# Where an attention's context is divided by its sums: inside the attentions or in the stages behind them

## The chip, the cores and the metric

One core of a Trainium2 chip. The time is that of one execution in device microseconds; a median of several executions is given, and one further execution was taken with the hardware profiler. TensorE multiplies matrices, VectorE and ScalarE work on tiles of 128 partitions, GpSimd does the same more slowly, SyncE issues most transfers.

## What is computed

B = 8 batches of S = 512 tokens with D = 256 channels, in float32. Four layers follow one another, each added to its input after a layer norm; the change touches the first one only:

```python
qkv = x @ Wqkv_w.T + Wqkv_b                       # 16 heads of 16 channels
ctx = causal_attn(q, k, v)                        # softmax(q k^T / 4) v
q2 = conv1d(ctx, conv_w, taps=3, padding=1) + conv_b
ctx2 = causal_attn(q2, k, v)
x = x + (ctx2 @ out_w.T + out_b)
...
x = x + moe(layernorm(x)); x = x + distance_attn(layernorm(x)); x = x + moe(layernorm(x))
```

## The kernel before

**Stages.** The kernel is a row of blocks, and all engines meet at the end of each: `project_qkv` (0 to 120 us), `attention` (attn1, to 412), `convolve` (422 to 500), `attention` again (attn2, to 796), `project_out` (805 to 902), `mix_experts`, `distance_attention`, `mix_experts`. A block ends when its last engine has passed its last wait. Every engine has a queue of its own which it works through in the order written; waits are on semaphores, and a waiting instruction holds up all behind it on its engine.

**An attention** works through 32 groups (8 batches of 4 groups of 4 heads). In group i TensorE makes the scores whose exponentials ScalarE takes (L886, L778), and, two groups ahead, those whose row maxima VectorE takes (L873, L804); it turns the maxima into rows (L859) and weighs the values of group i - 1 (L915). The undivided result, with the sums of the exponentials beside it, is copied from PSUM (L773) and stored to a tensor `weighed` in device memory (L716). SyncE's step i issues, in this order: k and q of group i + 3 (two transfers each, L541, once all exponentials of the groups before i are made), the row of shifts of group i + 1 (L707), v of group i + 1 (L711), and the store of group i - 1. TensorE's step i + 1 begins with waits for the shift row of its group and for k and q of group i + 3.

**The sums.** Once in four groups GpSimd loads a batch's sums (L752), VectorE inverts them (L838), and GpSimd stores them (L755) to a tensor `inverse`. The last batch's sums are done in the next block, by SyncE and VectorE (L620, L624, L628).

**The division.** The class `Context` does it for both attentions, once as input of the convolution (`conv_in`) and once as input of the projection (`proj_in`). `load` (L615, L617) issues four transfers for a batch: the undivided context, 2 x 256 KB, and the inverse sums, 2 x 256 KB, each row of them read 16 times so that it stands on each of a head's 16 partitions. `multiply` (L635) does the two products of 128 x 512 on GpSimd, `take_hi` (L641) rounds the ratio to TensorE's short format, `take_lo` (L646) takes what rounding left. There are two sets of buffers. Batches 0 and 1 are loaded in the last two SyncE steps of an attention, multiplied at its end by GpSimd, after its other work, and rounded by VectorE (`take_early`). Batches 2 to 7 are done in the next block: SyncE loads batch b + 2 in step b, GpSimd multiplies batch b + 1 in step b, ScalarE takes `take_hi`, VectorE `take_lo`.

**The convolution** (`convolve`): 18 matmuls of 512 columns for each of two halves of a batch (L1023), ScalarE and VectorE split the result in two parts (L221, L226), and SyncE stores them as the second attention's q (L234, L236). ScalarE reuses the buffer of a half only once the store of the batch before has landed. SyncE's step is: `context.load(b + 2)`, then the two stores.

**The projection** (`project_out`): 24 matmuls per batch (L1180), VectorE adds the result to the residual `x_res` (L1152), takes the moments (L180, L185), GpSimd makes the deviation (L192, L194), VectorE normalises the batch before (L201), TensorE turns it (L145), and so on to the gate (L1045, L1062). The projection's bias is added to the residual by GpSimd, one batch ahead (`add_bias`, L1108). GpSimd's step b is: `multiply(b + 1)`, `deviation(b - 1)`, `add_bias(b + 1)`. SyncE loads the 2 MB of expert weights early in this block.

The order of SyncE's and GpSimd's work is written out by hand; no planner moves it.

Of the kernel before, what the change touches and what calls it, by code (L numbers as in the profile page):

```python
# [12 lines left out]
P = 128  # L13
# [542 lines left out]
class ContextBuffers:  # L556


    def __init__(self, spare, rounded):
        at = KT * TAPS * D  # L560
        self.w = [rounded[:, i * at:(i + 1) * at].rearrange("p (k n) -> p k n", k=KT) for i in range(2)]
        tiles = [rounded[:, a:a + S + 2] for a in range(2 * at, ROUNDED, S + 2)]
        self.c = [[tiles[4 * p + 2 * i:4 * p + 2 * i + KT] for i in range(2)] for p in range(2)]
        rows = [spare[:, a:a + S] for a in range(0, 8 * S, S)]
        self.inverse, self.ratio = [rows[0:2], rows[2:4]], [rows[4:6], rows[6:8]]
        self.sums = spare[:, 8 * S:8 * S + H * S // P]


class Context:


    EARLY = 2

    def __init__(self, sh, name, buffers, first, raw):
# [3 lines left out]
        self.s_in = [sem(f"in{p}") for p in range(2)]  # L578
        self.s_ratio, self.s_hi, self.s_lo = sem("ratio"), sem("hi"), sem("lo")
        self.s_sums, self.s_inverse, self.s_stored = sem("sums"), sem("inverse"), sem("stored")  # L580
        self.s_whi, self.s_wlo, self.s_pad = sem("whi"), sem("wlo"), sem("pad")

# [3 lines left out]
    def pad(self, pool):  # L586
# [4 lines left out]
        pool.wait_ge(self.s_pad, 4 * KT)  # L591

# [17 lines left out]
    def load(self, sp, b, p):  # L610
        if not is_early(b):
            sp.wait_ge(self.s_lo, KT * (b - 1))
        for k in range(KT):
            groups = self.sh.weighed[bass.ds(NG * b + k * (NG // KT), NG // KT)]
            sp.dma_start(self.ratio[p][k][:, :], groups[:, :, 0].rearrange("g h c t -> (g h) c t")).then_inc(self.s_in[p], 16)  # L615
            rows = self.sh.inverse[b].rearrange("(h n) t -> h (n t)", h=H)[k * (H // KT):(k + 1) * (H // KT), :]
            sp.dma_start(self.inverse[p][k][:, :], rows.unsqueeze(1).broadcast_to([H // KT, HD, S])).then_inc(self.s_in[p], 16)  # L617

    def load_last_sums(self, sp):
        sp.dma_start(self.sums[:, :], sums_of(self.sh.weighed, B - 1)).then_inc(self.s_sums, 16)  # L620

    def invert_last(self, dve):
        dve.wait_ge(self.s_sums, 16)
        dve.reciprocal(self.sums[:, :], self.sums[:, :]).then_inc(self.s_inverse, 1)  # L624

    def store_last(self, sp):
        sp.wait_ge(self.s_inverse, 1)
        sp.dma_start(self.sh.inverse[B - 1], self.sums[:, :]).then_inc(self.s_stored, 16)  # L628
        sp.wait_ge(self.s_stored, 16)

    def multiply(self, pool, b, p, half):
        pool.wait_ge(self.s_in[p], 16 * 2 * KT * (half + 1))
        for k in range(KT):
            wait_apart(pool, self.s_ratio, KT * b + k)
            pool.tensor_tensor(self.ratio[p][k][:, :], self.ratio[p][k][:, :], self.inverse[p][k][:, :],  # L635
                               ALU.mult).then_inc(self.s_ratio, 1)

    def take_hi(self, copy, eng, b, p):
        for k in range(KT):
            eng.wait_ge(self.s_ratio, KT * b + k + 1)  # L640
            copy(self.part(0, b, p, k), self.ratio[p][k][:, :]).then_inc(self.s_hi, 1)  # L641

    def take_lo(self, dve, b, p):
        for k in range(KT):
            dve.wait_ge(self.s_hi, KT * b + k + 1)
            dve.tensor_tensor(self.part(1, b, p, k), self.ratio[p][k][:, :], self.part(0, b, p, k).bitcast(F32),  # L646
# [3 lines left out]
def attention(nc, sh, name, heads, v_ones, after):  # L650
# [6 lines left out]
    with ExitStack() as ctx:  # L657
# [38 lines left out]

        def there(i, n):
# [3 lines left out]
        with nc.Block() as block:  # L701
            @block.sync
            def _(sp):
# [14 lines left out]

                heads.load(sp, 0, 2)
# [5 lines left out]
                def step(i, r, turn):  # L725
# [19 lines left out]
            def _(pool):  # L745
                def step(i, r, turn):
# [1028 lines left out]
```

## Time and profile before

| | us |
|---|---|
| median of 3 executions | 1562.03 (1559.16 to 1564.96) |
| the profiled execution | 1567.17 |
| its span in the profile | 1565.6 |
| attention 1, TensorE's end to the convolution's start | 409.65 to 422.29 |
| attention 2, TensorE's end to the projection's start | 792.94 to 805.53 |

In the profile every engine has a busy time, and every instruction a line, a start, a duration and, where the engine was idle ahead of it, what released it. PE is TensorE, PEld its weight loads, DVE VectorE, ACT ScalarE, POOL GpSimd, and SPq is the queue in which SyncE issues transfers. `a<-b` reads: written from. A transfer has an issue, which takes time of the issuing engine, and a landing, which the profile counts from the issue. DMA share is the mean busy share of the core's 16 DMA engines.

### The profile page before, as it was taken

Reading aid. Unit: us, or ns where it says so; the run is one execution under the profiler, and the core shown is the slowest. Engines: PE = TensorE matmul, PEld = TensorE weight load, DVE = VectorE, ACT = ScalarE, POOL = GpSimd, SP = SyncE. Lnnn points to the kernel's source line nnn. Section 1 sums busy time; section 2 is a strip of 40 time slices with the busy share of each in tenths; the row PEclk is TensorE's granted clock in tenths of the full one; section 3 lists DMA queues with packets and bytes.
Section 4 is the critical chain, followed back from the end, with each engine's and each line's share of the span. In section 5 each row is a group of like instructions: output and inputs, shape, how many; then the busy total and the mean of one; then the engine's idle time right before and its main releaser. Section 6 shows DMA issues by size and latency. Waiting matters only on the chain. (4 is left out here: it accounts for less than half of the span.)

```text
span 1565.6 us, 31549 instructions
## 1 busy us (share of the span) xinstructions
PE 1387.1 (89%) x10596; PEld 1029.5 (66%) x10596; DVE 982.8 (63%) x1895; ACT 766.8 (49%) x1267; POOL 198.2 (13%) x224
## 2 busy tenths in 40 slices
PE   5969999999698999999945779999799999689998
PEld 4756666666376666666534558888587778468886
DVE  5757777778223777777727855565656666454444
ACT  2323767677321566767722235555443443245554
POOL 4100000000121000000026320000122221200000
PEclk9985999999799699999976889999899999789999
DMA  8994676766277466666543100000000000000000
GB/s 285 378 376 118 155 162 152 162 151 139 94 287 253 104 164 153 154 159 153 127 149 109 38 28 1 1 0 1 4 0 1 1 0 1 1 10 19 27 27 27
DMA packets 103077, 163.06 MB, mean 104 GB/s; under 512 B 10784, under 2 KB 53408, under 8 KB 101728
## 3 DMA queue, kind: packets, MB, share of 16 engines
q1 hardware_dynamic: 102112, 161.28, 36.4%
q0 software_dynamic: 896, 0.92, 0.2%
q8 instruction: 36, 0.59, 0.2%
q14 instruction: 33, 0.27, 0.1%
HBM read 94.01 MB, written 67.63 MB: 103 GB/s over the span
## 5 line engine op out<-in xcount | busy, mean ns | idle before, releaser
L778 ACT ACTIVATE attn_probs<-bank 128x512 f32<-128x512 f32 x640 | 347.7, 597 | 213.6 <-PE bank L866 210.8
L804 DVE TENSOR_REDUCE block_max<-bank 128x4 f32<-128x512 f32 x640 | 407.5, 679 | 61.2 <-PE bank L866 60.5
L873 PE MATMUL bank<-k,q 48*128 48x512 f32 (+3 forms) x1024 | 314.9, 401 | 19.5 <-PEq L278 12.9
L886 PE MATMUL bank<-q,k 49*128 49x512 f32 (+3 forms) x1024 | 305.8, 374 | 15.8 <-ACT attn_probs L778 14.6
L1372 PE MATMUL bank<-xt_sb,ffn_w 128*128 128x512 f32 (+1 forms) x1024 | 287.7, 403 | 6.4 <-POOL rounded L1256 6.4
L1278 ACT ACTIVATE spare<-bank,ffn_bias_e,ffn_share 128x512 f32<-128x512 f32 x256 | 199.1, 780 | 190.7 <-PE bank L1372 165.5
L1316 DVE TENSOR_TENSOR spare<-spare 128x512 f32<-128x512 f32 x224 | 154.3, 691 | 176.4 <-ACT spare L1278 176.4
L1372 PEld LDWEIGHTS bank<-xt_sb,ffn_w 128*128 128x128 f32 x1024 | 195.1, 193 | 51.7 <-POOL rounded L1256 6.6
L886 PEld LDWEIGHTS bank<-q,k 49*128 49x128 f32 x1024 | 164.8, 193 | 76.3 <-ACT attn_probs L778 60.7
L866 PE MATMUL bank<-later,pick 64*128 64x128 bf16 (+2 forms) x1280 | 203.6, 244 | 0.0
L866 PE MATMUL bank<-earlier,pick 64*128 64x128 bf16 (+2 forms) x1280 | 196.6, 238 | 0.0
L873 PEld LDWEIGHTS bank<-k,q 48*128 48x128 f32 x1024 | 171.8, 199 | 26.6 <-issue 17.0
L915 PE MATMUL bank<-attn_probs,attn_v 128*32 128x512 f32 (+3 forms) x2048 | 180.3, 449 | 0.7 <-issue 0.7
L1372 PE MATMUL bank<-xt_sb,rounded 128*128 128x512 f32 (+1 forms) x512 | 162.3, 399 | 0.0
L1372 PEld LDWEIGHTS bank<-xt_sb,rounded 128*128 128x128 f32 x512 | 98.1, 192 | 22.0
L866 PEld LDWEIGHTS bank<-later,pick 64*128 64x128 bf16 x1280 | 75.3, 100 | 21.0 <-issue 3.8
L1023 PE MATMUL bank<-rounded 128*128 128x512 f32 x288 | 70.7, 405 | 17.5 <-PEq L701 12.6
L866 PEld LDWEIGHTS bank<-earlier,pick 64*128 64x128 bf16 x1280 | 72.5, 98 | 16.0 <-issue 1.5
L915 PEld LDWEIGHTS bank<-attn_probs,attn_v 128*32 128x32 f32 x2048 | 47.8, 109 | 51.9 <-issue 34.8
L1023 PEld LDWEIGHTS bank<-rounded 128*128 128x128 f32 x288 | 55.2, 194 | 33.0 <-issue 19.7
L1504 ACT ACTIVATE spare<-spare,dist_k_norm 128x512 f32<-128x512 f32 x32 | 23.0, 717 | 91.4 <-DVE spare L1575 91.4
L752 POOL DMA_DIRECT2D attn_sums<-weighed x14 | 7.7, 550 | 435.1 <-DMA weighed<-attn_raw 435.1
(148 smaller groups left out, 1614.5 us busy)
## 6 DMA issues: line engine op xcount, KB each, us to landing
k<-k_parts SPq DMA_DIRECT2D x128, 192.0 KB, 3.6
q<-q_parts SPq DMA_DIRECT2D x128, 192.0 KB, 4.3
attn_v<-v_ones SPq DMA_DIRECT2D x64, 256.0 KB, 3.7
weighed<-attn_raw SPq DMA_DIRECT2D x64, 256.0 KB, 2.0
q_parts<-qkv_out_parts SPq DMA_DIRECT2D x16, 512.0 KB, 5.9
k_parts<-qkv_out_parts SPq DMA_DIRECT2D x16, 512.0 KB, 5.3
v_ones<-qkv_v SPq DMA_DIRECT2D x8, 1024.0 KB, 7.0
spare<-weighed SPq DMA_DIRECT2D x32, 256.0 KB
```

Source lines behind the costliest of these rows:

```text
L752: pool.dma_start(sums[:, :], sums_of(sh.weighed, turn - 1)).then_inc(s_sums, 16)
L778: act.activation(probs[r % 2][:, u, :], exp_bank[bank_of(u)][:, :], ACT.Exp, scale=SCALE).then_inc(s_exp_read, 1)
L804: dve.tensor_reduce(out, blocks, AX.X, ALU.max).then_inc(s_max_read, 1)
L866: return pe.matmul(out, sh.pick[at:at + TILE, half, :], mask, start=False, stop=last, skip_group_check=True)
L873: pe.matmul(max_bank[bank_of(u)][:, c:c + w], q[r][at:at + ROWS, h, qt * P:(qt + 1) * P], k[r][at:at + ROWS, h, 0:w], start=(c == 0), stop ...
L886: pe.matmul(exp_bank[bank_of(u)][:, c:c + w], k[r][at:at + ROWS + 1, h, kt * P:(kt + 1) * P], q[r][at:at + ROWS + 1, h, kt * P:S], start=( ...
L915: mm = pe.matmul(pv_bank[32 * h:32 * (h + 1), kt * P:S], v[r][:, kt, 32 * h:32 * (h + 1)], probs[r % 2][:, u, c:c + S - kt * P], start=(kt ...
L1023: mm = pe.matmul(out.banks[u][:, :], wp[wi][:, k, at:at + P], c[p][xi][k][:, t:t + S], start=(t == 0 and i == 0 and k == 0), stop=(t == TA ...
L1278: act.activation((acc[p][m] if e == 0 else relu[m])[:, :], unit_bank[(KT * e + m) % 4][:, :], ACT.Relu, scale=share[:, e:e + 1], bias=bias ...
L1316: dve.tensor_tensor(acc[p][m][:, :], acc[p][m][:, :], relu[m][:, :], ALU.add).then_inc(s_acc, 1)
L1372: mm = pe.matmul(unit_bank[u % 4][:, :], wp[wi][:, k, e, m * P:(m + 1) * P], sh.xt[:, xi, k, bass.ds(S * b, S)], start=(i == 0 and k == 0) ...
L1504: act.activation(probs[:, t, :], probs[:, t, :], ACT.Exp, bias=k_norm[p][:, t:t + 1]).then_inc(s_kernel, 1)
```

## The change

The products of batches 0 to 5 move into the attentions. SyncE loads batch b in the step after its inverse sums are stored (group 4b + 8, behind the group's own store), and GpSimd multiplies it in the next step (group 4b + 9). The ratios of all eight batches get places of their own in `spare`; there is one set of buffers for the inverse sums, in the place of later expert weights, so each load waits until the products of the batch before are done. The convolution and the projection divide only batches 6 and 7, and do it first: `load_rest` on SyncE stands ahead of everything else in its queue, `multiply_rest` on GpSimd too. The expert weights are loaded once all products are done. The bias of the projection is loaded at the start of the second attention and added there to the residual, one block of 128 tokens in each of GpSimd's 32 steps. Rounding of batches 0 and 1 stays at the end of the attentions, that of the others in the next blocks.

```diff
 class ContextBuffers:
...
-        rows = [spare[:, a:a + S] for a in range(0, 8 * S, S)]
-        self.inverse, self.ratio = [rows[0:2], rows[2:4]], [rows[4:6], rows[6:8]]
-        self.sums = spare[:, 8 * S:8 * S + H * S // P]
+        self.spare = spare
+        self.inverse = [experts[:, k, 2:4, :].rearrange("p e d -> p (e d)") for k in range(KT)]
+        self.sums, self.bias = experts[:, 0, 4, 0:H * S // P], experts[:, 1, 4, :]
...
 class Context:
...
+    def load_bias(self, sp):
+        if self.bias is not None:
+            sp.dma_start(self.bias_row, self.bias.unsqueeze(0).broadcast_to([P, D])).then_inc(self.s_bias, 16)
...
+    def add_bias(self, pool, i):
+
+        if self.bias is not None:
+            tokens = self.sh.x[:, bass.ds(i, 1), :]
+            pool.tensor_tensor(tokens, tokens, self.bias_row.unsqueeze(1), ALU.add).then_inc(self.s_biased, 1)
...
-    def load(self, sp, b, p):
-        if not is_early(b):
-            sp.wait_ge(self.s_lo, KT * (b - 1))
+    def load(self, sp, b):
+
+        sp.wait_ge(self.s_ratio, KT * b + 1)
...
+    def load_rest(self, sp):
+
+        sp.dma_start(self.sums, sums_of(self.sh.weighed, B - 1)).then_inc(self.s_sums, 16)
+        self.load(sp, B - 2)
+        sp.wait_ge(self.s_inverse, 1)
+        sp.dma_start(self.sh.inverse[B - 1], self.sums).then_inc(self.s_stored, 16)
+        sp.wait_ge(self.s_stored, 16)
+        self.load(sp, B - 1)
...
+    def multiply(self, pool, b):
+        wait_apart(pool, self.s_in, 16 * 2 * KT * (b + 1))
         for k in range(KT):
...
+            pool.tensor_tensor(self.ratio(b, k), self.ratio(b, k), self.inverse[k], ALU.mult).then_inc(self.s_ratio, 1)
+
+    def multiply_rest(self, pool):
+        for b in range(self.DIVIDED, B):
+            self.multiply(pool, b)
...
 def attention(nc, sh, name, heads, v_ones, after):
...
+        def divides(i, r, after):
+
+            return r == after and not (isinstance(i, int) and i < 2 * RING)
...
+                after.load_bias(sp)
                 heads.load(sp, 0, 2)
...
-                    if isinstance(i, int) and i >= GROUPS - after.EARLY:
-                        b = i - (GROUPS - after.EARLY)
-                        sp.wait_ge(s_inverse_out, 16 * (b + 1))
-                        after.load(sp, b, b)
-                each_group(sp, step, head=1)
+                    if divides(i, r, 0):
+                        sp.wait_ge(s_inverse_out, 16 * (turn - 1))
+                        after.load(sp, turn - 2)
+                each_group(sp, step, *BY_BATCH)
...
+                    after.add_bias(pool, i)
+                    if divides(i, r, 1):
+                        after.multiply(pool, turn - 2)
+                pool.sem_inc(after.s_ratio, 1)
+                after.pad(pool)
+                after.wait_bias(pool)
                 each_group(pool, step, *BY_BATCH)
-                after.pad(pool)
-                for b in range(after.EARLY):
-                    after.multiply(pool, b, b, 0)
...
 def convolve(nc, sh, context, bias, heads):
...
-                context.load_last_sums(sp)
-                context.store_last(sp)
-
-                def step(b, p, half, first, last):
-                    if not is_late(b):
-                        context.load(sp, b + 2, p)
+                context.load_rest(sp)
+
+                def step(b, p, half, first, last):
                     for u in range(KT):
                         out.store(sp, b, u)
...
 def project_out(nc, sh, context, gate_b, experts):
...
+                context.load_rest(sp)
                 sp.wait_ge(s_wlo, 1)
+                sp.wait_ge(context.s_ratio, KT * B + 1)
                 sp.dma_start(sh.experts[:, :, :, :], experts.rearrange("(k p) e n -> p k e n", p=P)).then_inc(sh.s_experts, 16)
...
-                def step(b, p, half, first, last):
-                    if not first and not last:
-                        context.multiply(pool, b + 1, 1 - p, half + p)
-                    if not first:
-                        ln.deviation(pool, b - 1)
-                    if not last:
-                        add_bias(b + 1)
-                add_bias(0)
-                each_batch(pool, step, head=2)
-                ln.deviation(pool, B - 1)
+                context.multiply_rest(pool)
+                for b in range(B):
+                    ln.deviation(pool, b)
```

## Rows read from the trace of the kernel before

**Rows 1.** The page, busy time per engine over the span
```profile
PE 1387.1 (89%) x10596; PEld 1029.5 (66%) x10596; DVE 982.8 (63%) x1895; ACT 766.8 (49%) x1267; POOL 198.2 (13%) x224
```

**Rows 2.** Waits of TensorE, 200 to 380 us: total, times, longest
```profile
PE bank L886 <- ACT attn_probs L778: 4.7, 16, 0.3
```

**Rows 3.** Timeline, end of attention 1: start, us, engine, line, [idle before]
```profile
407.59 0.59 SPq L615 DMA_DIRECT2D spare<-weighed  x1
...
410.37 0.34 SPq L716 DMA_DIRECT2D weighed<-attn_raw  x1
...
417.31 2.84 POOL L635 TENSOR_TENSOR spare<-spare 128x512 f32<-128x512 f32 x2 [5.57 <-DMA spare<-inverse]
...
420.53 1.29 DVE L646 TENSOR_TENSOR rounded<-spare,rounded 128x512 fp32r<-128x512 f32 x2
...
422.29 2.05 PE L1023 MATMUL bank<-rounded 128*128 128x512 f32 x4 [12.64 <-PEq L701]
```

**Rows 4.** Timeline, end of attention 2
```profile
793.66 0.37 SPq L716 DMA_DIRECT2D weighed<-attn_raw  x1
...
805.53 4.64 PE L1180 MATMUL bank<-rounded 128*128 128x256 f32 x24 [12.59 <-PEq L701]
```

**Rows 5.** Timeline of TensorE, convolution, first and last of six batches
```profile
442.12 8.56 PE L1023 MATMUL bank<-rounded 128*128 128x512 f32 x36 [0.84 <-DVE rounded L646]
...
489.11 8.68 PE L1023 MATMUL bank<-rounded 128*128 128x512 f32 x36 [0.36 <-DVE rounded L646]
```

**Rows 6.** Timeline of VectorE, projection
```profile
872.03 0.68 DVE L1152 TENSOR_TENSOR x_res<-bank,x_res 128x512 f32 x1
...
877.85 3.45 DVE L201 TENSOR_SCALAR proj_ln_tokens<-x_res,proj_ln_mv,proj_ln_rstd 128x256 f32<-128x256 f32 x4 [0.16 <-POOL proj_ln_rstd L194]
881.21 0.68 DVE L1152 TENSOR_TENSOR x_res<-bank,x_res 128x512 f32<-128x512 f32 x1
...
886.48 1.38 DVE L201 TENSOR_SCALAR proj_ln_tokens<-x_res,proj_ln_mv,proj_ln_rstd 128x256 f32<-128x256 f32 x4
```

**Rows 7.** The page, DMA issues: count, size, us to landing
```profile
weighed<-attn_raw SPq DMA_DIRECT2D x64, 256.0 KB, 2.0
```

**Rows 8.** Timeline, start of the convolution
```profile
427.88 0.62 SPq L615 DMA_DIRECT2D spare<-weighed  x1
...
430.48 0.46 SPq L234 DMA_DIRECT2D q_parts<-conv_out_parts  x1
...
439.31 0.69 ACT L221 ACTIVATE conv_out_parts<-bank,conv_bias 128x512 fp32r<-128x512 f32 x1 [5.71 <-DMA q_parts<-conv_out_parts]
```

**Rows 9.** Timeline, start of the projection
```profile
825.44 2.67 POOL L635 TENSOR_TENSOR spare<-spare 128x512 f32<-128x512 f32 x2 [11.38 <-DMA spare<-inverse]
...
829.47 2.43 DVE L201 TENSOR_SCALAR proj_ln_tokens<-x_res,proj_ln_mv,proj_ln_rstd 128x256 f32<-128x256 f32 x1 [13.20 <-POOL proj_ln_rstd L194]
```

**Rows 10.** Groups by line, GpSimd: total, mean ns, idle before
```profile
L1108 POOL TENSOR_TENSOR x_res<-x_res,proj_bias 128x1024 f32<-128x1024 f32 (+1 forms) x8 | 19.0, 2386 | 5.8 <-DMA gate_b_sb<-gate_b 5.8
```

**Rows 11.** Timeline of SyncE's queue, one group of attention 1
```profile
298.39 1.39 SPq L541 DMA_DIRECT2D k<-k_parts  x2
299.88 1.22 SPq L541 DMA_DIRECT2D q<-q_parts  x2
301.21 0.59 SPq L707 DMA_DIRECT2D q<-shift_rows  x1
```

**Rows 12.** Timeline of TensorE, start of the next group
```profile
306.78 0.50 PE L886 MATMUL bank<-q,k 49*128 49x512 f32 x1 [0.29 <-ACT attn_probs L778]
```

**Rows 13.** Tile q, 296 to 308 us
```profile
DMA to landing us min/median/max: 4.2/4.4/4.6
```

**Rows 14.** Stretches; last three columns: granted clock, DMA share, GB/s
```profile
299.30:305.10 5.80, 5.80 (x81) 3.44 (x78) 4.27 (x8) 3.59 (x8) 0.00 (x0) 1.00 0.93 181
400.60:406.60 6.00, 5.86 (x56) 2.70 (x48) 0.00 (x0) 3.67 (x9) 0.00 (x0) 0.81 0.46 163
422.30:426.40 4.10, 4.10 (x10) 3.23 (x11) 0.55 (x1) 0.00 (x0) 0.00 (x0) 0.50 0.08 12
```

More of the change, by code:

```diff
@@ L556, with __init__ @@
 class ContextBuffers:
-    def __init__(self, spare, rounded):
+    def __init__(self, spare, rounded, experts):
         at = KT * TAPS * D
@@ L563, in __init__, with ratio @@
         self.c = [[tiles[4 * p + 2 * i:4 * p + 2 * i + KT] for i in range(2)] for p in range(2)]
-        rows = [spare[:, a:a + S] for a in range(0, 8 * S, S)]
-        self.inverse, self.ratio = [rows[0:2], rows[2:4]], [rows[4:6], rows[6:8]]
-        self.sums = spare[:, 8 * S:8 * S + H * S // P]
+        self.spare = spare
+        self.inverse = [experts[:, k, 2:4, :].rearrange("p e d -> p (e d)") for k in range(KT)]
+        self.sums, self.bias = experts[:, 0, 4, 0:H * S // P], experts[:, 1, 4, :]
+    def ratio(self, b, k):
+        return self.spare[:, bass.ds(KT * S * b + S * k, S)]
 class Context:
     EARLY = 2
-    def __init__(self, sh, name, buffers, first, raw):
+    DIVIDED = B - 2
+    def __init__(self, sh, name, buffers, first, raw, bias=None):
         sem = lambda n: sh.semaphore(f"{name}_{n}")
@@ L577, in __init__ @@
         self.sums, self.inverse, self.ratio = buffers.sums, buffers.inverse, buffers.ratio
-        self.s_in = [sem(f"in{p}") for p in range(2)]
-        self.s_ratio, self.s_hi, self.s_lo = sem("ratio"), sem("hi"), sem("lo")
+        self.bias, self.bias_row = bias, buffers.bias
+        self.s_in, self.s_ratio, self.s_hi, self.s_lo = sem("in"), sem("ratio"), sem("hi"), sem("lo")
         self.s_sums, self.s_inverse, self.s_stored = sem("sums"), sem("inverse"), sem("stored")
         self.s_whi, self.s_wlo, self.s_pad = sem("whi"), sem("wlo"), sem("pad")
+        self.s_bias, self.s_biased = sem("bias"), sem("biased")
     def part(self, i, b, p, k):
@@ L622, in invert_last @@
     def invert_last(self, dve):
         dve.wait_ge(self.s_sums, 16)
[L624 to L632, printed above, removed]
+        dve.reciprocal(self.sums, self.sums).then_inc(self.s_inverse, 1)
@@ L1078, in project_out @@
         wp, c = context.w, context.c
-        bias_row = sb("bias", [P, D])
         s_const, s_whi, s_wlo = sem("const"), sem("whi"), sem("wlo")
-        s_biased, s_made, s_added = sem("biased"), sem("made"), sem("added")
+        s_made, s_added = sem("made"), sem("added")
         bank = sh.psum[2:4]
@@ L1088, in _ @@
             def _(sp):
[L1089 removed]
                 sp.dma_start(sh.gate_b[:, :], gate_b).then_inc(s_const, 16)
[L1091 to L1092 removed]
+                context.load_rest(sp)
                 sp.wait_ge(s_wlo, 1)
+                sp.wait_ge(context.s_ratio, KT * B + 1)
                 sp.dma_start(sh.experts[:, :, :, :], experts.rearrange("(k p) e n -> p k e n", p=P)).then_inc(sh.s_experts, 16)
[L1096 to L1099 removed]
             @block.gpsimd
             def _(pool):
[L1103 to L1119 removed]
+                context.multiply_rest(pool)
+                for b in range(B):
+                    ln.deviation(pool, b)
             @block.scalar
@@ L1145, in step @@
                 def step(b, p, half, first, last):
-                    dve.wait_ge(s_biased, b + 1)
                     for i in range(2):
```

43 lines of the change are left out of this document (13 added, 30 removed).

## The prediction, made before the changed kernel was built

> **What bounds the kernel now.** I read the busy shares first: TensorE is busy 89% of the span [rows 1]. The page's chain of waits covers only the last stage, which the change does not touch, so I read each touched stage by its own timeline. In both attentions TensorE runs without a pause worth naming: between 200 and 380 us it waits 4.7 us in all, every time for ScalarE's exponentials [rows 2]. Transfers, VectorE and GpSimd are hidden there, but transfers with little to spare (below). At the seams it is otherwise. After the first attention's last matmul TensorE stands idle 12.64 us, after the second's 12.59 us, and the last work before it starts again is the batch products on GpSimd and their rounding on VectorE [rows 3, 4]. In the convolution TensorE needs 8.6 us a batch and gets one done every 9.3 (six from 442.12 to 489.11 + 8.68 = 497.8) [rows 5]. In the projection VectorE sets the pace: in one batch, from one residual add to the same one of the next batch, 9.18 us pass [rows 6].
>
> **The seams.** The products of batches 0 and 1 leave the end of each attention. What is late next is the store of the last group, which GpSimd waits for as before. It is issued at 410.37 and 793.66; such a store lands 2.0 us after its issue [rows 7], and the next stage begins about 0.5 us after the last wait (rounding ends at 421.82, TensorE starts at 422.29) [rows 3]. So the stages start at about 412.9 in place of 422.29, and 796.2 in place of 805.53: **-9.4 and -9.3 us**. VectorE rounds batches 0 and 1 earlier, behind the weights, and has nothing else to do then.
>
> **The convolution.** Its only remaining loads (batches 6 and 7) now stand in SyncE's queue ahead of every output store. Batch 7's load waits until both products of batch 6 are done, because one inverse buffer is left. From the first issue of a batch's load to its product being done 9.7 + 2.8 us pass [rows 3]: load 6 is issued 0.8 us into the stage, its products end at 13.3, and load 7 is issued from 13.4. The first output store stands behind it. Before, from the issue of a load at 427.88, with the first store behind it, to the ACTIVATE that waited for this store (batch 1, same buffer) 11.43 us passed, and 2.8 more to TensorE's batch 2 [rows 5, 8]. So batch 2 starts at 13.4 + 11.4 + 2.8 = 27.6 us; before it was 442.12 - 422.29 = 19.8. That is +7.8. TensorE is idle for some 8 us then, so it restarts at the lower of its two clocks, 1.2 GHz. At this stage's start, after 12.64 us of idling, the granted clock was 0.50 for 4.1 us [rows 14]: +2.0. Afterwards nothing but stores moves and TensorE is the limit: from 442.12 to 497.8 it was idle 4.3 us between batches beside six times 8.57 (the first and the last of six) [rows 5], which goes. Sum of the convolution: 7.8 + 2.0 - 4.3 = **+5.5 us**.
>
> **The projection.** GpSimd now does both last batches' products before the first deviation. Load 7 is issued at 13.4 us as above; its products end near 25.9 and the first normalise starts at 27.3 us (before: 829.47 - 805.53 = 23.9; there too it stood behind two products, which ended at 828.11, 1.4 us ahead) [rows 9]. What follows is faster. While GpSimd adds the bias, the four normalise instructions take 3.45 us together; with GpSimd idle they take 1.38 [rows 6]. The add and the products are gone, so a batch costs VectorE 9.18 - 2.07 - 0.1 = 7.0 us. Normalise 6 comes at 27.3 + 6 x 7.0 = 69.3 us; before, it came at 886.48 - 805.53 = 80.95. From there the tail is unchanged. That is **-11.6 us**. The expert weights' load moves behind the last product, to about 26 us; it is wanted by the next stage, some 60 us later, so nothing. The bias load and its wait at attention 2's start: 0.35 us of SyncE, taken as nothing.
>
> The Trainium skill, "SBUF — State Buffer", section "Who interferes with whom", says that VectorE's tensor_scalar between SBUF operands and GpSimd lock each other out, and that an instruction with one SBUF input outside such modes is free. The row pair 3.45 and 1.38 agrees with the first half.
>
> **GpSimd in the attentions.** It gets 12 products in each attention, 1.4 us each [rows 3], and 32 bias adds in the second, a quarter of 2.4 us each [rows 10]. It was nearly idle there and nobody waits for it within a group. VectorE's maxima read PSUM; that they are slowed beside GpSimd no row shows, the nearest (the residual add from PSUM) takes 0.68 us in every batch [rows 6]. I take nothing; the far end is 2.7 us per batch less the 1.8 us that VectorE is idle per group, 12 times: +11.
>
> **The loads in the attentions.** This is the term that decides. SyncE issues four transfers (1 MB) for one batch right after a group's store, ahead of the next group's k and q. They occur 6 times in each attention; after the last no k and q follow, so 10 count. What is the slack? In a group SyncE issues k at 298.39, q at 299.88 and 300.5, the shift row at 301.21; q lands 4.4 us after issue, so near 304.9, and TensorE's next group, which waits for them in its first instruction, starts at 306.78 [rows 11 to 13]. Slack: 1.9 us. Then (a) SyncE's issues take 2.6 us [rows 8], which alone brings q 0.7 us too late. (b) The transfer itself: the tail's load ran from 400.6 to 406.6 with a DMA share of 0.46 and 163 GB/s [rows 14]. So 1 MB keeps about half of the engines full for 6.2 us and the rest idle. k, q and v of a group fill all 16 to 0.93 for 5.8 us [rows 14]. On the busy half the order is: the group's store until about 1.2 us (counted from k's old issue), the load until 7.4, on its slowest engine 8.4 (the product began 9.7 us after the first issue [rows 3]), then k and q. These are 768 KB of 1 MB, so 4.3 us of the 5.8 when all 16 engines carry them; on the late half alone I put them between 2 and 4. They land between 10 and 13 us, and are wanted at 8.4. That is a stop of 1.6 to 4.6 us; I take the middle, 3.1. That engines work in order of issue is what the convolution shows: its store behind a load took 8.8 us from issue to its user [rows 8], twice what q needs. (c) The clock: in the tail, where TensorE was busy 5.86 of 6.0 us after gaps of under 1 us, the granted clock was 0.81 on the mean, so half for 2.3 us [rows 14], which costs 1.1. A stop of 3 us will do that more often than not: 1.0 each. Sum: 10 x 4.1 = **+41 us**.
>
> The Trainium skill, "DMA: Bandwidth & Descriptors", section "Why a DMA increments its semaphore by 16 and not by 1", says that a transfer is spread over the largest number of engines up to 16 that divides the outermost dimension of both sides, and on the lowest-numbered ones. Here that is 8, and the share of 0.46 agrees. It speaks against the change: by it all four transfers of a load sit on the same 8 engines, and the shift row, with 2, sits on two of those. By it the sum is mine; spread over 16 engines, a load would hold each 3.1 us and the stop would be under 1 us.
>
> **Sum.** -9.4 + 5.5 - 9.3 - 11.6 = -24.8 us without the stops, +41 with them: **+16 us**. The profiled execution took 1567.2 us (span 1565.6), 5.1 above the median of 1562.0; the change would make it 1583, and the median 1578.
>
> **Rivals.**
> A (0.50), forecast: 1578 us; its own range 1563 to 1593, by stops of 1.6 to 4.6 us. It turns at 2.5 us lost per load: below that the change gains.
> B (0.18), only SyncE's issue counts, since k and q overtake or finish fast on the idle half: 0.7 us each, +7 - 25 = -18, 1544 us. For it: the mean DMA share in an attention leaves room. Against: all engines must finish before the semaphore is full.
> C (0.17), the other side: no stop at all; k and q land within the 1.9 us of slack. Then the seams and the projection decide: 1537 us. It needs load transfers that do not queue ahead of k and q.
> D (0.15), the stop is 4.6 us, with the clock falling each time (1.7, between the 1.1 and the 2.0 above): 63 - 25 = +38, 1600 us.
>
> **How the numbers follow.** The likeliest is A. The range 1536 to 1602 takes in A, B, C at its value and most of D; the term left open for the maxima (+11) and the spread of each case lie beyond either end. What a measurement of this kernel can tell from no change is about 0.5%, 8 us. Slower: nearly all of A above 1570 and D, 0.55. Faster: C and most of B, 0.30. Same: the rest, 0.15.
>
> **What would show it.** In the attentions of the changed kernel: TensorE's first score matmul of one group in four shows an idle time of 2 to 5 us released by k's or q's DMA, ten times; if the waits still name only ScalarE, A is wrong. TensorE's idle at both seams is near 3.5 us. In the convolution batch 2 starts 27 us in, after a gap of 8. In the projection the first normalise comes at 27 us and then one every 7. If VectorE's maxima get longer than 0.68 us, the GpSimd term was not nothing.

## The result: 1644 us in place of 1562, and where the time went

| | before | after |
|---|---|---|
| median of four runs | 1561.8 us | 1644.1 us (1636.5 to 1649.8) |
| ratio | 1 | 1.052 (95% interval 1.047 to 1.057) |
| profiled execution | 1567.2, span 1565.6 | 1636.5, span 1634.7 |
| TensorE busy | 1387.1 us (89%) | 1415.2 us (87%) |
| attention 1, first to last matmul | 114.0 to 409.65: 295.6 | 113.7 to 465.2: 351.5 |
| attention 2 | 500.8 to 792.9: 292.1 | 550.9 to 889.3: 338.4 |

The change is 5% slower, and both attentions carry it. TensorE does the same 10596 matmuls and is busy 28 us longer with them. The page of the kernel after, its first row and q's row among the DMA issues (its median landing, 4.6 us, hides that one group in four is late):

```profile
PE 1415.2 (87%) x10596; PEld 1038.7 (64%) x10596; DVE 970.0 (59%) x1895; ACT 767.2 (47%) x1267; POOL 200.3 (12%) x248
...
q<-q_parts SPq DMA_DIRECT2D x128, 192.0 KB, 4.6
```

What TensorE waited for over the whole span (total, times, longest). Before, such a list named ScalarE alone between 200 and 380 us [rows 2]:

```profile
PE bank L916 <- DMA q<-q_parts: 39.2, 6, 7.2
PE bank L916 <- DMA q<-shift_rows: 29.4, 6, 7.8
...
PE bank L1047 <- DVE rounded L669: 6.8, 1, 6.8
PE bank L1047 <- PEq L728: 4.6, 1, 4.6
PE bank L1182 <- PEq L728: 4.6, 1, 4.6
```

Twelve stops at the first score matmul of a group, one for each batch loaded in an attention, 68.6 us in all. Ten of them last 5.6 to 7.8 us, the last one of each attention 1.85 and 1.0. The last three lines are the new gap in the convolution and the two seams, 4.6 us in place of 12.6 [rows 3, 4].

The first of the stops in SyncE's queue (start, duration, line, transfer). L635 and L637 are the load's four issues:

```profile
205.38 0.62 SPq L738 DMA_DIRECT2D attn_v<-v_ones  x1
209.68 0.35 SPq L743 DMA_DIRECT2D weighed<-attn_raw  x1
210.42 0.74 SPq L635 DMA_DIRECT2D spare<-weighed  x1
211.37 0.66 SPq L637 DMA_DIRECT2D experts<-inverse  x1
212.29 0.66 SPq L635 DMA_DIRECT2D spare<-weighed  x1
213.14 0.63 SPq L637 DMA_DIRECT2D experts<-inverse  x1
214.07 1.42 SPq L541 DMA_DIRECT2D k<-k_parts  x2
215.58 1.22 SPq L541 DMA_DIRECT2D q<-q_parts  x2
216.91 0.61 SPq L734 DMA_DIRECT2D q<-shift_rows  x1
```

and in windows (start:end, length, busy time of PE, PEld, DVE, ACT, POOL, granted clock, DMA share, GB/s), with the matmul that ends the stop:

```profile
212.00:214.00 2.00, 2.00 (x28) 1.31 (x21) 1.30 (x3) 0.78 (x3) 0.53 (x1) 1.00 0.52 139
214.00:216.00 2.00, 2.00 (x33) 1.27 (x30) 1.38 (x4) 1.01 (x3) 0.00 (x0) 1.00 0.54 155
216.00:218.00 2.00, 2.00 (x31) 1.11 (x28) 1.88 (x3) 2.00 (x4) 0.00 (x0) 1.00 0.98 263
218.00:220.00 2.00, 0.02 (x2) 0.00 (x0) 0.91 (x2) 0.65 (x2) 0.00 (x0) 1.00 1.07 234
...
222.00:224.00 2.00, 0.00 (x0) 0.00 (x0) 0.00 (x0) 0.00 (x0) 1.48 (x2) 0.66 1.09 333
224.00:226.00 2.00, 1.98 (x15) 1.61 (x16) 0.69 (x1) 0.67 (x2) 0.00 (x0) 0.50 0.75 208
```
```profile
224.02 0.79 PE L916 MATMUL bank<-q,k 49*128 49x512 f32 x1 [6.00 <-DMA q<-shift_rows]
```

While the load is alone (212 to 216) the engines are half busy. k comes 3.7 us late out of SyncE (214.07, where 210.3 followed the store), and then meets engines that are full until 224. TensorE stands from 218.0 to 224.0; the granted clock falls while it stands (0.66 in the last 2 us), and it goes on at 0.50, the 1.2 GHz level. How long q's two transfers of 215.58 take from their issue to their landing (tile q, 214 to 218 us; 4.2 to 4.6 before [rows 13]):

```profile
DMA to landing us min/median/max: 6.5/6.8/7.2
```

The attentions as two stretches, same columns:

```profile
113.70:465.30 351.60, 308.06 (x3360) 188.43 (x3360) 226.16 (x407) 192.34 (x351) 23.29 (x34) 0.85 0.55 141
550.90:889.30 338.40, 294.85 (x3360) 182.97 (x3360) 225.38 (x403) 191.64 (x351) 45.77 (x66) 0.88 0.56 142
```

Outside the attentions the change gained, about as forecast. Convolution and projection:

```profile
469.85 19.42 PE L1047 MATMUL bank<-rounded 128*128 128x512 f32 x72 [4.64 <-PEq L728]
...
496.09 2.49 PE L1047 MATMUL bank<-rounded 128*128 128x512 f32 x5 [6.82 <-DVE rounded L669]
```
```profile
919.09 1.38 DVE L201 TENSOR_SCALAR proj_ln_tokens<-x_res,proj_ln_mv,proj_ln_rstd 128x256 f32<-128x256 f32 x4 [16.98 <-POOL proj_ln_rstd L194]
926.11 1.37 DVE L201 TENSOR_SCALAR proj_ln_tokens<-x_res,proj_ln_mv,proj_ln_rstd 128x256 f32 x4
932.88 1.37 DVE L201 TENSOR_SCALAR proj_ln_tokens<-x_res,proj_ln_mv,proj_ln_rstd 128x256 f32 x4
```

| stage (profiled executions) | forecast | measured |
|---|---|---|
| seams | -9.4, -9.3 | -8.0, -8.0 |
| convolution, to attention 2's first matmul | +5.5 | 78.5 to 81.1: +2.5 |
| projection, first matmul to the next stage's first | -11.6 | 100.65 to 84.1: -16.6 |
| the two attentions | +41 | +55.8 and +46.2: **+102** |
| the stages behind and before | 0 | -3 |

The sum is 69 us, the difference of the two spans.

### The profile page after: what moved, and what is told of

It is laid out like the page before. It is cut to its first block and busy times, and to the rows that moved or that the text cites. A ratio compares the mean times of both kernels' runs of the same rounds, so it can differ in the third digit from the quotient of the medians.

```text
span 1634.7 us, 31410 instructions
## 1 busy us (share of the span) xinstructions
PE 1415.2 (87%) x10596; PEld 1038.7 (64%) x10596; DVE 970.0 (59%) x1895; ACT 767.2 (47%) x1267; POOL 200.3 (12%) x248
## 5 line engine op out<-in xcount | busy, mean ns | idle before, releaser
L916 PE MATMUL bank<-q,k 49*128 49x512 f32 (+3 forms) x1024 | 319.4, 391 | 83.3 <-DMA q<-q_parts 39.2
L903 PE MATMUL bank<-k,q 48*128 48x512 f32 (+3 forms) x1024 | 330.5, 416 | 18.6 <-PEq L278 12.3
L916 PEld LDWEIGHTS bank<-q,k 49*128 49x128 f32 x1024 | 174.5, 204 | 145.6 <-issue 77.2
L896 PE MATMUL bank<-later,pick 64*128 64x128 bf16 (+2 forms) x1280 | 210.0, 250 | 0.0
L896 PE MATMUL bank<-earlier,pick 64*128 64x128 bf16 (+2 forms) x1280 | 204.6, 247 | 0.0
L903 PEld LDWEIGHTS bank<-k,q 48*128 48x128 f32 x1024 | 180.0, 208 | 26.0 <-issue 16.3
L945 PE MATMUL bank<-attn_probs,attn_v 128*32 128x512 f32 (+3 forms) x2048 | 195.4, 481 | 0.3 <-issue 0.3
L845 DVE CAST shift_rows<-bank 16x128 fp32r<-16x128 f32 x64 | 17.8, 279 | 77.1 <-PE bank L889 77.1
```

What stands on the lines that cost most here:

```text
L845: dve.tensor_copy(shift_rows[r % 2][:, :], shift_bank[0:GH * TT, 0:P]).then_inc(s_shift_rows, 1)
L896: return pe.matmul(out, sh.pick[at:at + TILE, half, :], mask, start=False, stop=last, skip_group_check=True)
L903: pe.matmul(max_bank[bank_of(u)][:, c:c + w], q[r][at:at + ROWS, h, qt * P:(qt + 1) * P], k[r][at:at + ROWS, h, 0:w], start=(c == 0), stop ...
L916: pe.matmul(exp_bank[bank_of(u)][:, c:c + w], k[r][at:at + ROWS + 1, h, kt * P:(kt + 1) * P], q[r][at:at + ROWS + 1, h, kt * P:S], start=( ...
L945: mm = pe.matmul(pv_bank[32 * h:32 * (h + 1), kt * P:S], v[r][:, kt, 32 * h:32 * (h + 1)], probs[r % 2][:, u, c:c + S - kt * P], start=(kt ...
```

## The experiments

Theories: **(1)** the load's bytes hold half of the DMA engines while k, q and the shift row need them; **(2)** SyncE's time for the four issues makes k and q late; **(3)** GpSimd's products and additions slow the rest; **(4)** the bytes count alone, however spread over engines and time. All edits are to the kernel after. "Attentions" is the sum of both stretches, "stops" what TensorE waits for DMAs at the first score matmul. Each ratio is to executions of the kernel before made beside the run (medians 1559.7 to 1564.4 us). Five runs are probes that leave out or change part of the division and are of no other use: no load, products of one column, small transfers, and the two with plain rows.

| run | median us | ratio to before (95%) | attentions | stops |
|---|---|---|---|---|
| after | 1644.1 | 1.052 (1.047 to 1.057) | 690.0 | 68.6 |
| no load, no product | 1533.9 | 0.980 (0.977 to 0.984) | 587.3 | 0 |
| products of one column | 1638.0 | 1.046 (1.042 to 1.050) | 692.4 | 71.8 |
| small transfers | 1557.6 | 0.995 (0.993 to 0.998) | 608.8 | 13.1 |
| plain rows, 16 engines | 1585.3 | 1.015 (1.008 to 1.023) | 633.8 | 24.5 |
| ahead of the store | 1581.0 | 1.013 (1.010 to 1.017) | 632.7 | 22.7 |
| plain rows and ahead | 1534.8 | 0.984 (0.981 to 0.988) | 584.3 | 0 |
| GpSimd's queue | 1626.4 | 1.041 (1.038 to 1.044) | 684.7 | 64.3 |
| quarters | 1558.9 | 0.999 (0.997 to 1.001) | 616.4 | 19.6 |
| quarters ahead | 1536.9 | 0.985 (0.982 to 0.988) | 588.4 | 0 |
| convolution's order | 1633.4 | 1.046 (1.043 to 1.050) | 693.2 | 72.0 |
| quarters ahead, that order | 1530.5 | 0.979 (0.976 to 0.982) | 584.5 | 0 |

**No load, no product.**

```diff
-                    if divides(i, r, 0):
-                        sp.wait_ge(s_inverse_out, 16 * (turn - 1))
-                        after.load(sp, turn - 2)
...
-                        after.multiply(pool, turn - 2)
+                        pool.sem_inc(after.s_ratio, KT)
+                        pool.sem_inc(after.s_in, 16 * 2 * KT)
...
+                after.fill(pool)
```

> The changed kernel without any load and without any product inside the attentions (the six batches' context isn't read, a memset of GpSimd stands in its place, so their division and their context are left out); the bias additions and everything outside the attentions stay. Theory 1 (the load's transfers stand ahead of the next group's k, q and shift row on half of the DMA engines): all twelve stops of TensorE, 5.6 to 7.8 us each, go, the attentions come back to 295.6 and 292.1 us from 351.5 and 338.4, and the time is 1644 - 102 = 1542 us. Theory 2 (only SyncE's own time for the four issues, 3.7 us): the same 1542, since the issues go too. Theory 3 (GpSimd's work in the attentions costs it, products and additions): the first attention comes back, the second stays above 300 us for its additions, 1550 or more. Above 1550 with no stops left would mean that the seams or the last two batches cost more than read.

```profile
114.00:408.80 294.80, 284.66 (x3360) 179.59 (x3360) 225.10 (x407) 191.13 (x351) 15.20 (x23) 0.94 0.60 146
495.40:787.90 292.50, 282.52 (x3360) 178.53 (x3360) 223.49 (x403) 191.01 (x351) 37.65 (x55) 0.95 0.60 143
```

These windows are the two attentions. Without loads both are back at the times of before, the second one with its 32 additions (GpSimd busy 37.65 us in place of 15.20). So the additions cost nothing, and loads with their products cost 102.7 us: 690.0 - 587.3. Of this TensorE's busy time, for the same 3360 matmuls, is 308.06 + 294.85 - 284.66 - 282.52 = 35.7 us (the clock), and idle time the other 67. The median came out 8 us below the 1542 expected. The profiled spans, 1634.7 and 1535.3, differ by 99.4 as expected; the median of after lies 7.5 us above its profiled time.

**Products of one column.**

```diff
-            pool.tensor_tensor(self.ratio(b, k), self.ratio(b, k), self.inverse[k], ALU.mult).then_inc(self.s_ratio, 1)
+            part = self.ratio(b, k)[:, 0:columns]
+            pool.tensor_tensor(part, part, self.inverse[k][:, 0:columns], ALU.mult).then_inc(self.s_ratio, 1)
...
```

> The changed kernel with the products of the six batches one column wide (so those batches are left undivided): all loads stay, GpSimd's two products of 1.24 us become next to nothing. Theories 1 and 2: 1644 us, no change, the twelve stops stay at 6.6 us. Theory 3 (GpSimd's products slow VectorE's or TensorE's way): 5 us or more per batch are gone, 1640 - 12 x 2.5 = 1610 or less.

1638.0 us, its interval overlapping that of after; 71.8 us of stops remain. The products are not the cause, and by the run before neither are the additions: theory 3 falls.

**Small transfers.**

```diff
-            sp.dma_start(self.ratio(b, k), groups[:, :, 0].rearrange("g h c t -> (g h) c t")).then_inc(self.s_in, 16)
+            n = H // KT * rows_each
+            sp.dma_start(self.ratio(b, k)[0:n, :],
+                         groups[:, :, 0].rearrange("g h c t -> (g h) c t")[:, 0:rows_each]).then_inc(self.s_in, 16)
...
```

> The changed kernel with the same four issues on SyncE at the same place, but each transfer of 8 rows of 2 KB in place of 128 (so the six batches' context is left out, products over 8 partitions): the issues are kept, the bytes are gone. Theory 2 (SyncE's 3.7 us of issues ahead of the next shift row, k and q): no change, near 1644 us, stops of 6 us and more stay. Theory 1 (the bytes ahead in the queue): stops shrink to what 3.7 us of issue leaves over a slack of 1.9 us, at most 1.8 us each and mostly none, so 1542 to 1565 us.

```profile
213.27 0.35 SPq L640 DMA_DIRECT2D spare<-weighed  x1
...
214.82 0.28 SPq L643 DMA_DIRECT2D experts<-inverse  x1
215.38 1.41 SPq L541 DMA_DIRECT2D k<-k_parts  x2
...
222.29 0.49 PE L925 MATMUL bank<-q,k 49*128 49x512 f32 x1 [1.40 <-DMA q<-q_parts]
```

These are rows of SyncE's queue and of TensorE around the first load. A transfer of 8 rows is issued in 0.35 us, the one of 128 in after in 0.74, so this run keeps 2.1 us of the 3.65 us delay, not all of it. A delay of 2.1 gives a stop of 1.4 us. **The slack is 0.7 us, where I had read 1.9.** Theory 2 has a part: 21.5 of the 102.7 us in the attentions at 2.1 us of issues, and more at 3.7.

**Plain rows, 16 engines.**

```diff
+            if plain:
+                for tile, n in ((self.ratio(b, k), 0), (self.inverse[k], 1)):
+                    rows = self.sh.weighed[NG * b + k * (NG // KT) + n].rearrange("h n c t -> (h n c) t")
+                    sp.dma_start(tile, rows).then_inc(self.s_in, 16)
+                continue
...
```

> The changed kernel with each of the four transfers of a load inside the attentions reading 128 rows that lie one behind the other in HBM (rows of the same batch that aren't the right ones, so six batches are divided wrongly): same issues, same place, same 256 KB each, but spread over all 16 DMA engines in place of 8. Theory 1 (a queue of 7.5 us on one half of the engines): the load is over in about 3.7 us on each engine, the stops fall from 6.6 us by about 3.7 us to some 3 us, and the time to 1644 - 12 x (3.7 to 5) = 1584 to 1600 us. Theory 4 (the bytes alone count, however spread, because the engines together are the limit): no change, 1635 to 1650 us. Theory 2: no change.

```profile
214.00:216.00 2.00, 2.00 (x27) 1.28 (x19) 1.25 (x3) 0.77 (x3) 0.53 (x1) 1.00 0.93 310
216.00:218.00 2.00, 2.00 (x33) 1.27 (x30) 1.42 (x3) 1.00 (x3) 0.00 (x0) 1.00 0.93 307
```

With the load alone in the queue the engines are now busy to 0.93 and move 310 GB/s; after had 0.54 and 155. The stops fall from 68.6 us to 24.5, the time to 1585. The same bytes at the same place: theory 4 falls in the half that says "however spread". But the issues aren't the same, as the text ahead of the run has it. SyncE's queue around the first load:

```profile
211.72 0.35 SPq L748 DMA_DIRECT2D weighed<-attn_raw  x1
212.46 0.37 SPq L638 DMA_DIRECT2D spare<-weighed  x1
...
214.77 1.41 SPq L541 DMA_DIRECT2D k<-k_parts  x2
216.27 1.22 SPq L541 DMA_DIRECT2D q<-q_parts  x2
```

A transfer of 128 rows that lie one behind the other is issued in 0.37 us, not 0.74, so k comes 1.3 us earlier than in after. The edit changes two things at once; the table at the end of this section parts them.

**Ahead of the store.**

```diff
+                    if divides(i, r, 0):
+                        sp.wait_ge(s_inverse_out, 16 * (turn - 1))
+                        after.load(sp, turn - 2)
                     if not is_first(i):
                         store_weighed(i - 1, r + 1)
-                    if divides(i, r, 0):
-                        sp.wait_ge(s_inverse_out, 16 * (turn - 1))
-                        after.load(sp, turn - 2)
```

> The changed kernel with the four transfers of a load issued one place earlier on SyncE: behind the group's load of v and before the store of the previous group's context, for which SyncE waits 4.3 us (205.38 + 0.6 to 209.68) with its DMA queue empty from 208.5. Nothing is left out. Theory 1 (bytes of the load ahead of k, q and the shift row on half of the engines): the load starts behind v's packets, about 2 us before it did, and part of the issues falls into SyncE's idle time; every stop is shorter by 2 to 4 us (2.5 to 4.5 us left of 6.6), the time 1644 - 12 x (2 to 4 and as much as 1 of clock) = 1584 to 1620 us. If only the number of bytes ahead of k and q counted, wherever they stand: no change. If only the issue time counted: at least the 24 us that the run with small transfers kept, so 1620 us.

```profile
PE bank L916 <- DMA q<-shift_rows: 11.6, 5, 2.7
PE bank L916 <- DMA q<-q_parts: 11.1, 5, 2.7
```

Three moved lines take 57 us off the attentions and 63 off the median: no stop is over 2.7 us (TensorE's waits). The issues now fill the 4.3 us in which SyncE waits for the store's data, and k is issued within 0.2 us of its time.

**Plain rows and ahead** (both edits).

> The changed kernel with both single edits on whole loads: all four transfers issued ahead of the group's store, and read from 128 rows that lie one behind the other in HBM, so over 16 engines (rows of the same batch that aren't the right ones: six batches are divided wrongly). If a stop is the load's time on the engines less what the place and a slack of some 2 us hide: 6.6 - 4.3 (early alone) - 4.4 (16 engines alone) is below nothing, no stop over 0.5 us remains, and the time is 1534 to 1542 us. If both edits take away the same part of the stop: 1575 to 1580 us, as each alone.

1534.8 us, no stop, attentions at 584.3. Had both edits taken away the same part of the stop, 23 us of stops would have stayed.

**GpSimd's queue.**

```diff
+                    if divides(i, r, 0):
+                        pool.wait_ge(s_inverse_out, 16 * (turn - 1))
+                        after.load(pool, turn - 2, after.s_soft)
...
```

> The changed kernel with the loads inside the attentions issued by GpSimd in its own queue in place of SyncE's, at GpSimd's step of the same group; same bytes, same 8 engines, but no longer ahead of k, q and the shift row in SyncE's queue and none of SyncE's time. Theory 1 as order in one queue: the engines take the two queues' packets by turns, k and q are late by half of the load's time at most: stops of 1 to 3 us, 1555 to 1590 us. If it is the engines' bytes whatever the queue: stops stay near 6 us less the 2 us that SyncE's issues cost, about 1610 us. GpSimd's issues may last some microseconds each; the additions behind them wait, for which nobody waits.

```profile
198.00:200.00 2.00, 2.00 (x28) 1.48 (x29) 1.74 (x4) 1.12 (x3) 0.04 (x1) 1.00 0.95 283
200.00:202.00 2.00, 2.00 (x36) 1.45 (x28) 1.38 (x3) 1.01 (x3) 0.00 (x0) 1.00 0.97 209
202.00:204.00 2.00, 1.58 (x24) 0.70 (x22) 1.72 (x4) 2.00 (x5) 0.00 (x0) 1.00 1.05 238
204.00:206.00 2.00, 0.00 (x0) 0.00 (x0) 0.63 (x2) 0.22 (x1) 0.00 (x0) 1.00 1.06 188
```

A miss: 1626, above both numbers I gave. With none of SyncE's time used and another queue, TensorE still stops for 4.3 to 7.1 us, twelve times (two of them, 9.4 us, stand in the list of waits without a DMA's name). The engines are full for the 8 us in which k (issued 195.9) and q (197.8) have to pass (windows at the first load). q lands 8.4 to 9.3 us after its issue, where after had 6.5 to 7.2. So standing ahead in SyncE's ring isn't the point, as theory 1 first had it; time on the engines is. The load is released by the landing of the inverse sums and issued from 195.64 on, beside the group's store (195.26) and k: queue and place in time both differ from the run before. Whether this queue would do well at that run's place, I didn't try.

**Quarters.**

```diff
-                    if divides(i, r, 0):
-                        sp.wait_ge(s_inverse_out, 16 * (turn - 1))
-                        after.load(sp, turn - 2)
+                    if divides(i, r, r):
+                        after.load_part(sp, turn - 2, r, s_inverse_out)
...
```

> The changed kernel with one of a load's four transfers in each of the four groups of a batch (the context's halves in groups 0 and 1, the reciprocals' in groups 2 and 3, products in group 3), each behind the group's store as before; all bytes and all issues stay, nothing is left out. Theory 1 with a slack: one transfer of 256 KB takes 7.5 / 4 = 1.9 us of 8 engines and 0.9 us of SyncE, and the slack of a group is about 2 us (what TensorE stood of the load's 8 us was 6.6), so a stop is 0 to 1 us and mostly 0: 1534 (the time without any load) to 1560 us, and 1545 most likely. Rival (total: every byte of the loads costs what it costs, so four small stops make one large one): 48 stops of 1.6 us, no change from 1644. Rival (each issue on SyncE costs 0.5 us as in the run with small transfers, 24 us for 48): 1558 us or more.

1558.9 us, in the range but 14 above the value I took; 30 small stops of 19.6 us in all. The slack of 0.7 us again: one issue (0.9 us with its gap) and 256 KB on half of the engines don't fit into it. That the same bytes cost 29 us where they cost 103 in one piece ends what is left of theory 4: each piece may use the slack anew.

**Quarters ahead.** The same, each transfer ahead of the group's store.

> Nothing left out: quarters of a load issued ahead of the group's store of context, without the new order in the convolution. It splits the step from 1558.9 us (quarters behind the store) to 1530.5 us (with both). If the transfers' place in the group makes it (the engines are then empty for some 2 to 4 us): 1535 us, no stop over 1 us, attentions at 292 to 293 us each; the rest of 4 us is the convolution's. If each of SyncE's issues costs something wherever it stands: above 1545.

1536.9 us, attentions at 588.4, no wait for a DMA. All issues and all bytes are still there, and the attentions take 1 us more than without any load. Neither issues nor bytes cost much as such; only where they stand does.

**The convolution's order.**

```diff
-                context.load_rest(sp)
+                context.load_rest(sp, last=False)
...
                     for u in range(KT):
                         out.store(sp, b, u)
+                    if isinstance(b, int) and b == 1:
+                        context.load_last(sp)
...
```

> The changed kernel with one thing moved in the convolution: SyncE loads the last batch behind the output stores of batches 0 and 1 in place of ahead of them; nothing is left out, the attentions stay as they are. If that order makes TensorE's gap of 6.8 us ahead of batch 2 (ScalarE waits 11.7 us for batch 0's stores): the gap shrinks to 3.3 us, as in the run with quarters and this order, and the time falls by 3.5 to 6 us with the clock: 1638 to 1641 us. If the gap came from the loads' arrival instead: no change, 1644.

```profile
507.30 2.92 PE L1053 MATMUL bank<-rounded 128*128 128x512 f32 x6 [3.35 <-DVE rounded L673]
```

TensorE's timeline in the convolution: the gap of 6.82 us is gone and one of 3.35 us comes 13 us later (39.3 us into the stage in place of 26.2). ScalarE waits 8.2 us for stores there: those of the batch behind the moved load are issued from 495.9 on, behind its four transfers and k and q of the next attention (489.8 to 495.2). From the stage's first matmul to the next stage's 77.5 us pass in place of 81.1. The median fell by more (1633.4, below both numbers I gave), but its interval touches that of after and the two profiled executions show no fall (1637.8 and 1636.5), so I count only the 3.5 us of the trace.

**Quarters ahead and that order**, nothing left out.

> Nothing left out: quarters as above, but each transfer issued before the group's store of context, in the time in which SyncE waits for it (4.3 us a group, queue empty), and in the convolution the load of the last batch moved behind the output stores of batches 0 and 1. Theory 1: no stop is left in the attentions, 102 us of 110 come back, and the convolution loses its 6.8 us gap ahead of batch 2: 1644 - 102 - 5 = 1535 us, 1528 to 1545, which is 1.5 to 2% less than the kernel before the change. If each issue costs 0.5 us: 1555 us. If the place of the transfer doesn't matter: the time of the run with quarters behind the store, less 5 us.

```profile
114.90:406.90 292.00, 281.77 (x3360) 177.91 (x3360) 224.69 (x407) 190.95 (x351) 23.46 (x34) 0.95 0.67 168
489.20:781.70 292.50, 282.30 (x3360) 178.05 (x3360) 223.42 (x403) 190.96 (x351) 45.81 (x66) 0.95 0.67 164
```

1530.5 us, **2.1% faster than the kernel before** (0.976 to 0.982) and 7% faster than the one after. The DMA share in the attentions is 0.67, where after had 0.55: the same bytes in less time, and nobody waits for them.

**The first stop taken apart.** How late q is issued (from v's issue of the step before to q's, less the 6.46 us of the run without loads), how late it lands (the longest of its two landings, less 4.7 us in the run without loads), and the stop of TensorE that follows:

| run | issued late by | landing | late by | sum | stop |
|---|---|---|---|---|---|
| after | 3.7 | 7.2 | 2.5 | 6.2 | 6.0 |
| small transfers | 2.2 | 4.5 | -0.2 | 2.0 | 1.4 |
| plain rows | 2.4 | 5.7 | 1.0 | 3.4 | 2.9 |
| ahead of the store | 0.2 | 7.2 | 2.5 | 2.7 | 2.1 |
| GpSimd's queue | 0.4 | 9.3 | 4.6 | 5.0 | 4.3 |

In every run the stop is the sum less 0.2 to 0.7 us of slack. So at the first load of after SyncE's time for the four issues makes 3.7 of 6.2 us, and the landing on full engines the other 2.5. Plain rows took off 1.3 us of the first and 1.5 of the second; the place ahead of the store took off 3.5 us of the first and nothing of the second. The second load of after gives the same (3.8 and 2.5 us). At the third to fifth and at the one before the longest stop (7.83 us) q is again issued 3.8 us late, but lands 3.7 to 4.4 us late. Each of the two causes is about half of a stop.

## Why the prediction was wrong, point by point

- **What bounds the kernel**: right. TensorE in the attentions, with transfers that have little to spare.
- **The seams**: -9.4 and -9.3 forecast, -8.0 each measured. The stage behind starts 4.6 us after the last matmul, not 3.3. The last store is issued at 465.96 and lands 2.0 us later, as forecast; from there to the stage's start 1.9 us pass (469.85), not the 0.5 read behind VectorE's rounding. Why, no run shows.
- **The convolution**: mechanism right. Load 7 is issued 482.29 - 469.85 = 12.4 us in (13.4 forecast), ScalarE waits 11.69 us for batch 0's stores, batch 2 starts after 26.2 us (27.6) behind a gap of 6.8 (8). The sum was +2.5 in place of +5.5: batch 2 is 1.4 us less late, and from it to the next attention 3.9 us are gained where the clock's +2.0 and the idle time's -4.3 made 2.3 (that idle time was 4.0 us; the rows' 8.56 and 8.68 have the mean 8.62, not 8.57).
- **The projection**: the first normalise came 25.2 us in (27.3), then one every 6.7 us (7.0), four instructions in 1.38 us each time. -16.6 in place of -11.6; the first normalise 2.1 us and six batches 1.5 us early make 3.6 of the 5.0 missing; the rest lies in the tail that I took as unchanged.
- **GpSimd in the attentions at nothing**: right. VectorE's maxima take 680 ns on the mean (679 before), and the runs with one-column products and without loads show no cost. The far end of +11 was not needed; the 1.8 us of idle VectorE in it stands in no row.
- **The loads: this is the step that failed.** "I take the middle, 3.1 ... 1.0 each. Sum: 10 x 4.1 = +41." Measured: 102.7 / 12 = 8.6 per load, 5.6 idle and 3.0 by the clock. The mechanism was right (SyncE's issues, half of the engines, k and q behind the load); four sizes were off, all in one direction:
  - *Slack* 1.9 us: it is 0.7. I worked it out from q's median landing, but TensorE waits for the last of k, q and shift row (the shift row's landing stands in no view); the run with small transfers measures it, and all runs together give 0.2 to 0.7.
  - *SyncE's issues* 2.6 us: in the attention k is 3.7 us late. I took the spacing of 0.65 us from the convolution's head [rows 8]; within the attention the same issues stand 0.9 us apart.
  - *The landing* "between 10 and 13 us" after k's old issue: the first stop ended at 224.02, 13.7 us after 210.3, and later ones were longer by up to 1.8. q is issued 3.7 us late and lands up to 7.2 us after its issue, up to 9.1 at the longest stop. The middle of the range had no row behind it; the run's value lies beyond the far end.
  - *The clock* 1.0 per load: it costs 3.0. In the tail of attention 1 it stayed low for the last 20 us:

```profile
445.00:450.00 5.00, 4.50 (x39) 2.31 (x29) 4.09 (x9) 2.63 (x5) 0.00 (x0) 0.50 0.06 18
...
455.00:460.00 5.00, 5.00 (x37) 2.38 (x38) 0.00 (x0) 2.52 (x6) 0.00 (x0) 0.50 0.00 0
```

  These are windows of the kernel after. TensorE is busy there, and its last stop had been one of 1.85 us at 439.28. Before, the last 15 us of this attention ran at 0.94, 0.72 and 1.00 (395 to 400, to 405, to 409.6), and the 0.81 that I used is one window out of them [rows 14].
- **"10 count", the sixth load costs nothing**: nearly. No k and q follow it, but the shift row does, and its loads end in stops of 1.85 and 1.0 us.
- **The Trainium skill**, "DMA: Bandwidth & Descriptors", section "Why a DMA increments its semaphore by 16 and not by 1": the rule that puts such a load on 8 engines held, by the share of 0.54 against 0.93 for plain rows. The "under 1 us" that I derived from it for 16 engines did not: 24.5 us of stops remained, 2.4 on each of ten, because SyncE's issues still came 2.4 us late and the slack was mis-sized there too.
- **The rivals**: D (1600 us) had the right direction, with 4.6 + 1.7 us per load where 5.6 + 3.0 came. B's cause, SyncE's issue, is real and about half of a stop, but with 3.8 us in place of 2.6. C (no stop) is what quarters at a different place in the same queue give: with them the change is worth what the other stages gain.
- **The range** ended at 1602 because the bounds of stop and clock were each taken from inside one estimate and no case put the far ends together with a smaller slack.

## What to carry to other kernels

A transfer added to a queue that works just in time is priced by its place: look for the time in which the issuing engine waits (here 4.3 us a group ahead of the store, with a DMA share of 0.07 in 208 to 210), cut the transfer to fit, and it is nearly free. The same bytes cost 29 us as quarters one place later, 45 us in one piece ahead of the store and 103 us in one piece behind it. Take the slack from the last of all transfers that the waiting instruction needs, and measure it with a small one: a transfer of few rows at the disputed place gives it in one run, if its own time to issue is read beside it. An experiment that changes a transfer's shape changes its time to issue too: read both before naming a cause. A stop of TensorE is to be priced with the clock it loses after it.

## What the hardware showed that I had not expected

- For each microsecond of stop the clock cost more with short stops than with long ones. TensorE's busy time in the attentions, against 567.2 us without loads, rose by 22.8 us for 22.7 us of stops of 1.6 to 2.7 us each (ahead of the store), by 16.5 for 19.6 us of stops under 1.5 us (quarters), by 35.7 for 68.6 us (after).
- The time to issue a transfer depends on its shape, not on its rows alone: SyncE took 0.63 to 0.74 us for each transfer of a load in after (128 rows), 0.34 to 0.37 us for 128 rows that lie one behind the other, and 0.28 to 0.35 us for 8 rows.
- A second DMA queue gave k and q no way around: with the load in GpSimd's queue, issued beside them, q landed 8.4 to 9.3 us after its issue and the stops were 4.3 to 7.1 us (5.6 to 7.8 with the load in SyncE's).
